# One gate activation and one product over two PSUM banks, in the batches of a routed mixture

**Profile.** How to read it: one execution, slowest core, us unless ns; L and a number is a source line. 1 busy time by engine, 2 the same in 40 slices (tenths; PEclk the granted TensorE clock), 3 DMA queues, 4 the chain that set the end, 5 groups by cost and what they waited for, 6 DMA issues and landing times.

```text
span 1715.8 us, 28092 instructions
## 1 busy us (share of the span) xinstructions
PE 1183.3 (69%) x8918; PEld 974.0 (57%) x8918; DVE 740.1 (43%) x2622; ACT 606.7 (35%) x1497; POOL 672.4 (39%) x749
## 2 busy tenths in 40 slices
PE   4877777684101199999287775467888988699870
PEld 3656445463001079998286765245666666599870
DVE  4655454454100067776143333335555543332332
ACT  3544333331000025555143332233444443266540
POOL 1033342436777300001524333465556553400436
PEclk9987676755555589999598887555656555599995
DMA  6333532301112125655254444222221111122332
GB/s 167 79 87 102 168 95 69 93 21 44 58 65 66 48 64 146 170 168 171 64 152 129 128 129 116 68 56 71 73 57 47 52 46 39 35 64 84 87 86 69
DMA packets 251184, 151.49 MB, mean 88 GB/s; under 512 B 56178, under 2 KB 236578, under 8 KB 251042
## 3 DMA queue, kind: packets, MB, share of 16 engines
q1 hardware_dynamic: 164706, 68.91, 14.7%
q0 software_dynamic: 20480, 41.98, 8.2%
q10 hardware_dynamic: 65856, 38.81, 7.6%
HBM read 77.24 MB, written 72.35 MB: 87 GB/s over the span
## 4 chain that ended last, share of the span: by engine, by line
PE 51%; issue 15%; another core or an unknown queue 13%; DVE 9%; ACT 5%; POOL 5%; DMA 1%; SPq 0%; DVEq 0%; POOLq 0%; ACTq 0%
PE bank L745 6%; PE bank L773 5%; PE bank L557 4%; PE bank L811 4%; PE bank L821 4%; PE bank L570 4%; PE bank L535 3%; DVE x L1517 3%; PE bank L760 3%; PE bank L586 2%; PE bank L625 2%; PE bank L624 2%; PE bank L727 2%; POOL late_rows L1633 2%
## 5 line engine op out<-in xcount | busy, mean ns | idle before, releaser
L1597 POOL DMA_INDIRECT expert_rows<-xn2T,slot x256 | 247.9, 968 | 87.7 <-issue 82.0
L1612 POOL DMA_INDIRECT xn2T<-expert_results,slot x128 | 121.4, 948 | 394.8 <-DMA expert_results<-arena 224.1
L983 ACT ACTIVATE arena<-bank 128x176 f32<-128x176 f32 x224 | 69.5, 317 | 255.5 <-remote 145.8
L745 PE MATMUL bank<-wexp,arena 128*128 x768 | 149.4, 342 | 14.0 <-issue 12.1
L760 PE MATMUL bank<-cst,arena 128*88 128x128 f32 x448 | 73.5, 289 | 122.8 <-issue 107.7
L888 ACT ACTIVATE work<-bank 128x512 f32<-128x512 f32 x128 | 76.5, 598 | 209.2 <-PE bank L557 156.2
L1435 DVE COPY arena<-bank 88x512 f32<-88x512 f32 x112 | 76.5, 683 | 167.4 <-remote 95.6
L773 PE MATMUL bank<-wexp,arena 88*128 x768 | 112.2, 291 | 48.1 <-DVE arena L1435 38.1
L1612 POOL DMA_INDIRECT late_rows<-expert_results,slot x128 | 124.3, 971 | 51.6 <-issue 36.3
L745 PEld LDWEIGHTS bank<-wexp,arena 128*128 128x128 f32 x768 | 128.3, 208 | 19.9 <-issue 17.3
L1638 POOL TENSOR_SCALAR ve<-mv 128x2 f32<-128x2 f32 (+1 forms) x52 | 11.8, 227 | 321.4 <-DVE mv L1140 254.0
(11 more groups left out here) (205 smaller groups left out, 2452.7 us busy)
## 6 DMA issues: line engine op xcount, KB each, us to landing
arena<-expert_rows SPq DMA_DIRECT2D x384, 64.0 KB
expert_results<-arena ACTq DMA_DIRECT2D x96, 256.0 KB
expert_rows<-zero SPq DMA_DIRECT2D x288, 64.0 KB
arena<-in_ctxT ACTq DMA_DIRECT2D x32, 256.0 KB
expert_rows<-xn2T,slot POOLq DMA_INDIRECT x320
xg<-expert_rows SPq DMA_DIRECT2D x80, 64.0 KB
expert_results<-yb ACTq DMA_DIRECT2D x20, 256.0 KB
wx<-in_mix SPq DMA_DIRECT2D x16, 256.0 KB
```

The source lines that it names most:

```text
L745: mm = pe.matmul(out[:, b * 2 * I0:(b + 1) * 2 * I0], xgT[:, n % 2, 2 * h + b, :], wflat[:, bass.ds(offsets[m][2 * h + b], 2 * I0)], start ...
L1597: pool.indirect_dma_start(xs, bass.IndirectOffsetOnAxis(ap=slot[:, t, k:k + 1], axis=0), xn2all[:, t, :].bitcast(I32), None).then_inc(s_sc ...
L1612: pool.indirect_dma_start(yg[h][:, t // 2 % 2, t % 2, k, :].bitcast(I32), None, ys, bass.IndirectOffsetOnAxis(ap=slot[:, t, k:k + 1], axis ...
```

**Starting point.**

- time, median of 3 runs: 1710.46 us (1709.39 to 1717.02)
- the profiled execution's own time: 1717.57 us
- its span in the profile: 1715.8 us
- mean granted TensorE clock: 0.734
- TensorE matmul busy: 1183.3 us, 69%
- VectorE busy: 740.1 us, 43%
- ScalarE busy: 606.7 us, 35%

**Computes.**

```python
def _mlp(x, gw, uw, dw):
    return jax.nn.silu(x @ gw.T) * (x @ uw.T) @ dw.T
...
expert_out = jax.vmap(lambda gw_, uw_, dw_: _mlp(x, gw_, uw_, dw_))(Wg, Wu, Wd)
routed = jnp.einsum('eth,te->th', expert_out, rw)
shared = _mlp(x, Sg, Su, Sd)
out = (routed + shared).reshape(B, S, H)
```

**Modification.** A batch's two Silu operations become one over both banks of the pair, and so do its two products. For this the four banks of the two pairs are declared as one tensor. The activation waits for both banks' matmuls; the semaphores of activation and product count once per batch instead of twice.

```diff
-        bank = [ctx.enter_context(nc.psum_tensor(f"bank{i}", [P, 512], F32)) for i in range(8)]
+        bank = [ctx.enter_context(nc.psum_tensor(f"bank{i}", [P, 512], F32)) for i in range(2)]
+        four = ctx.enter_context(nc.psum_tensor("four", [P, 4, 512], F32))
+        bank += [four[:, i, :] for i in range(4)]
+        bank += [ctx.enter_context(nc.psum_tensor(f"bank{i}", [P, 512], F32)) for i in range(6, 8)]
...
                     for h in range(2):
                         if n > 1:
-                            pe.wait_ge(b_h, 2 * (n - 2) + h + 1)
+                            pe.wait_ge(b_h, n - 1)
...
                 def turn_hidden(n):
-                    pe.wait_ge(b_h, 2 * n + 2)
+                    pe.wait_ge(b_h, n + 1)
...
                 def gate(n):
-                    for h in range(2):
-                        act.wait_ge(b_gu, 2 * n + h + 1)
-                        act.activation(hs[:, n % 2, 2 * h:2 * h + 2, :],
-                                       bank[2 + 2 * (n % 2) + h][:, 0:4 * I0].rearrange("p (b g i) -> p b g i", b=2, g=2)[:, :, 0, :],
-                                       ACT.Silu).then_inc(b_act, 1)
+                    act.wait_ge(b_gu, 2 * n + 2)
+                    act.activation(hs[:, n % 2, :, :].rearrange("p (h b) i -> p h b i", h=2),
+                                   four[:, 2 * (n % 2):2 * (n % 2) + 2, 0:4 * I0].rearrange("p h (b g i) -> p h b g i", b=2, g=2)[:, :, :, 0, :],
+                                   ACT.Silu).then_inc(b_act, 1)
...
                 def hidden(n):
-                    for h in range(2):
-                        dve.wait_ge(b_act, 2 * n + h + 1)
-                        if h == 0 and n > 1:
-                            dve.wait_ge(b_ht, n - 1)
-                        dve.tensor_tensor(hm[:, n % 2, 2 * h:2 * h + 2, :], hs[:, n % 2, 2 * h:2 * h + 2, :],
-                                          bank[2 + 2 * (n % 2) + h][:, 0:4 * I0].rearrange("p (b g i) -> p b g i", b=2, g=2)[:, :, 1, :],
-                                          ALU.mult).then_inc(b_h, 1)
+                    dve.wait_ge(b_act, n + 1)
+                    if n > 1:
+                        dve.wait_ge(b_ht, n - 1)
+                    dve.tensor_tensor(hm[:, n % 2, :, :].rearrange("p (h b) i -> p h b i", h=2), hs[:, n % 2, :, :].rearrange("p (h b) i -> p h b i", h=2),
+                                      four[:, 2 * (n % 2):2 * (n % 2) + 2, 0:4 * I0].rearrange("p h (b g i) -> p h b g i", b=2, g=2)[:, :, :, 1, :],
+                                      ALU.mult).then_inc(b_h, 1)
```

**Estimate beforehand.** TensorE was taken as the bound in the first routed half, busy 49.71 of 50 us. The sum was 1710.5 + 3 (weight-picking groups) + 1 (plain batches), about 1714 us, with a range of 1707 to 1723.

**After the run.** About level: a run takes 0.47% more time than it did.

The changed kernel takes 1722.21 us (median of 39 runs, 1712.28 to 1733.0) beside 1712.64 us for the kernel before (39 runs, 1701.25 to 1726.22). The medians are 9.6 us apart; the ratio of the means, which the comparison goes by, is 1.0047, with a 95% interval of 1.0030 to 1.0063: slower by 8.0 us (0.0047 x 1712.64), at least 5.1 and at most 10.8. The time lies inside the predicted range, near its upper end; the forecast increase was 3.5 us (1714 less 1710.46), less than the interval's lower end.

A forecast was written before the change was run, and what follows sets the result against it.

The forecast's parts named there:

- saved engine time would be worth little: First routed half: TensorE, busy 49.71 of 50 us, is the bound, so busy time saved on VectorE and ScalarE gains little.
- The sizes of the merged operations: Silu and product over 352 columns: 464 ns for the activation and about 525 for the product, estimated by widths.
- the delay of 0.33 us: Behind the last gate-and-up matmul, 0.32 + 0.34 us becomes 0.46 + 0.53: hidden rows ready about 0.33 us later.
- Plain batches fit into the slack: Plain batch, hidden rows to transposes' weight load: slack is 0.33 us, so the delay just fits or costs under 0.1.
- The copy has 0.14 us of slack, so 0.2 us is lost in each of 16 groups: Batches picking weights: copy of hidden rows has 0.14 us before down products; about 0.2 us lost per three-batch group, 3 us.
- Plain batches of both halves add perhaps 1 us, as much of the second half waits for other things: Plain batches in both routed halves: perhaps 1 us more in all, much of the second half waiting for other things.
- the rival by which each of the 96 routed batches loses 0.15 us: Handover to TensorE uses up the slack: 14 us, 1725 us; chance of any slowdown over 0.5% was 0.20.

**Why the prediction was right in direction and too small.**

The runs show the cause of a part of the loss, 3.2 us in the first half of the routed batches and about 1.8 in the second half's batches with combining products, of 8.0 in all: the merged Silu must wait for both banks' matmuls and then needs 463 ns, and the merged product 518, so a batch's hidden rows are ready about 0.33 us later (0.46 + 0.52 against 0.32 + 0.34 behind the last matmul). VectorE works in order, so the picking operations or combining products that stand behind the product move by the same 0.33 us, and with them the copy of the turned hidden rows, for which TensorE's down products wait. In the first half of the routed batches that wait grew from 1.1 us (once) to 6.1 us (16 times), three batches went from 9.44 to 9.70 us, and the 48 batches from 153.2 to 156.4 us. With two Silus and two products as before, but the first Silu held back until both banks were done, three batches took 9.68 us; with only the product merged, 9.56; with the merging taken out of the batches that have picking or combining work behind, 9.44.

The prediction had the direction and, for the first half, the mechanism, and its time lay in its range; but the increase that it added up, 3.5 us, is below the interval of the measured one (5.1 to 10.8), and it was the range's width that took the time in. For the reading of slack below, two batches of the kernel before, the first undisturbed, with their row transposes (L727) and down products (L773):

```profile
705.27 0.60 PE L727 MATMUL bank<-cst,arena 128*128 128x128 f32 x4
705.71 1.06 PE L773 MATMUL bank<-wexp,arena 88*128 x8
...
708.32 0.60 PE L727 MATMUL bank<-cst,arena 128*128 128x128 f32 x4
708.94 1.15 PE L773 MATMUL bank<-wexp,arena 88*128 x8
```

- That saved engine time would be worth little was right. ScalarE's 18.9 us and VectorE's 10.9 us of less work did not make the kernel shorter; in the first half TensorE had been busy 49.71 of 50 us before. The Trainium skill's page "Perfetto Trace Analysis", section "Optimizing Scalar/DVE Operations", says that grouping into larger operations can improve throughput if the engine is saturated; this trace agrees with the condition: neither engine was saturated (ScalarE 35% and VectorE 43% of the span), and the grouped form was slower.
- The sizes of the merged operations (464 and 525 estimated, 463 and 518 measured) and the delay of 0.33 us were right.
- "Plain batches fit into the slack" was right for the routed batches. One without work behind its product takes 2.96 us before and after, so the rival by which each of the 96 routed batches loses 0.15 us did not come about.
- "The copy has 0.14 us of slack, so 0.2 us is lost in each of 16 groups" had the right place and was mis-sized. There was no slack: I set the copy's end against the down products' weight load without asking whether that load was already late. In an undisturbed batch the down products begin 0.44 us behind the row transposes (705.27 and 705.71); in the one I read, 0.62 (708.32 and 708.94). They were waiting already, so all of 0.33 us was passed on; the next batch gave back 0.07. Measured: 0.26 a group where nothing else disturbed it, and 3.2 us over the first half (3 forecast; that these agree is in part luck, as 16 times 0.26 is 4.2 and some groups were held up by other waits in either kernel). The same page of the Trainium skill, section "Summary: the profiler window per engine type", says that the end of a TensorE instruction in the profile is an estimate; the trace agrees, since the down products begin while the transposes' shown length of 0.60 us still runs.
- "Plain batches of both halves add perhaps 1 us, as much of the second half waits for other things" is the step that failed. I looked at the waits and not at what stands behind the product there: eight combining products in one of four batches. Such a batch takes 4.60 us instead of 4.27 where nothing else disturbs it, which would be 3.3 us for ten; the nine that the profiles show as periods took 1.8 us more together.
- The shared batches were not in the sum at all. Their chain of gate and up, Silu, product and transposes now binds at 2.93 us, where TensorE's own work bound at 2.74. In the profiled pair this was given back: from the last block table to the first routed batch they took 36.0 and 36.1 us, because the granted clock of one stretch differed (0.66 before, 1.00 after).

What stays open is the rest, about 3 of the 8.0 us (5.1 to 10.8). The first half holds 3.2; the batches with combining products hold 1.8 in the profile and can add up to 3.3. But from the first gate and up of the second half to the last down products the profiled pair differs by 1.0 us only (262.6 and 263.6), while the same stretch took 268.6 us with only the product merged and 270.3 with the merging in the second half alone, whose ratio was 1.0023 (0.9987 to 1.0058). In this stretch the granted clock went to and fro between its two levels in every profile (mean 0.82 before, 0.84 after), so one profile of each kernel does not tell what the later products cost there. With the merging left only in batches with no picking or combining work behind the product, the kernel still took 1.0030 (1.0004 to 1.0055) of the time before, and no stage that the profiles resolve shows why.

**What to carry to other kernels.**

Merging two operations saves time on their engine (two Silus of 317 ns became one of 463), and it makes the first half of the data wait for the second: ask first when the last result is ready, not how busy the engine is. An engine that works in order passes a late operation on to everything queued behind it, so look at what stands behind the changed operation and who waits for that, in each kind of batch apart. Slack is read against an undisturbed repetition of the same step; a gap beside a modelled end may already be a wait.

**What the runs showed of the hardware that was not expected.**

The faster shared batches lost what they had gained to TensorE's clock. Eight profiles show the same spot, behind a gap in which TensorE waits for VectorE's work on the keys. In the four whose shared batch takes 2.74 to 2.79 us the granted clock of the 5 us behind it was 0.66 of full speed; in the four with 2.85 to 2.93 it stayed at 1.00. The windows of the kernel before and of the one after (stretch and its length, busy us of PE, PEld, DVE, ACT, POOL with instructions, clock, DMA share, GB/s):

```profile
627.30:632.30 5.00, 5.00 (x25) 3.88 (x25) 3.09 (x13) 1.02 (x3) 0.00 (x0) 0.66 0.02 3
```

```profile
623.60:628.60 5.00, 4.66 (x32) 3.85 (x32) 3.44 (x15) 0.74 (x2) 0.00 (x0) 1.00 0.01 3
```

0.66 is a mean over time at 2.4 and at 1.2 GHz; four gate-and-up matmuls took 2.55 us there, against 1.35 at the full clock. So the stage from the last block table to the first routed batch took 36.0 us before and 36.1 after. In the 4 us ahead of that stretch TensorE was busy 2.28 us before and 2.47 after.
